# Recommendation model: a table's two half-precision sums added by TensorE in the accumulator's bank, and three pieces of a table for four

### What does this kernel compute?

```python
x = mlp(dense_x, bottom)                                  # 13 -> 512 -> 256 -> 64
pooled = vmap(lambda tab, ix: take(tab, ix, axis=0).sum(axis=1))(tables, indices)
                       # 26 tables of 12500 rows x 64, 20 lookups for each sample
Tcat = concatenate([x[:, None, :], transpose(pooled, (1, 0, 2))], axis=1)
Z = einsum('bim,bjm->bij', Tcat, Tcat)
R = concatenate([x, Z[:, li, lj]], axis=1)                # pairs below the diagonal
y = mlp(R, top, sigmoid_last=True)                        # 415 -> 512 -> 256 -> 1
```

### What was edited?

TensorE's bank now goes as a whole (128 partitions x 256) through one scaled copy on ScalarE to `scaled`. Two f32 matmuls with a constant matrix of ones and zeros (`adding`, made by GpSimd at the start) add its lower and upper halves in the unused half of the same bank, tile h on partitions 64h to 64h+63. VectorE places both tiles with one multiplication by a mask (`own_tile`). The table is cut in three pieces of 36, 34 and 28 rows where there were four of 28, 28, 28 and 14, and the slots of the steps are moved to match.

```diff
-PIECES = (28, 28, 28, 14)
+PIECES = (36, 34, 28)
...
-        lo_part = sb(ctx, "lo_part", [D, B])
-
-        y = lo_part[0:1, :]
+        scaled = sb(ctx, "scaled", [P, B])
+
+        adding = sb(ctx, "adding", [P, TILES, P])
+        own_tile = sb(ctx, "own_tile", [P, TILES, 1])
+
+        y = scaled[0:1, :]
...
+        pooled_ps = [bank[:, B:B + P] for bank in acc]
...
-        hi_slot = {3: 0, 6: 1, 8: 2, UNITS: 3}
-        lo_slot = {4: 0, 7: 1, UNITS: 2, UNITS + 1: 3}
-        second_hi_slot = {4: 0, 6: 1, 8: 2}
-        second_lo_slot = {5: 0, 7: 1}
+        hi_slot = {4: 0, 7: 1, UNITS: 2}
+        lo_slot = {5: 0, 8: 1, UNITS + 1: 2}
         assert all(slot > summed_slot[q] for slot, q in hi_slot.items()) and len(hi_slot) == len(lo_slot) == NP
         HI_BEFORE, LO_BEFORE = sum(s < UNITS for s in hi_slot), sum(s < UNITS for s in lo_slot)
 
         ONEHOT_LEAD = 3
         FIRST_PAIRS = (ONEHOT_LEAD + 1) // 2
 
-        abs_slot = {0: 0, 2: 1, 4: 2, 6: 3}
+        abs_slot = {2: 0, 4: 1, 6: 2}
         MAX_PIECE, MAX_TABLES = 1, 2
-        head_abs_after = {3: 2, 4: 3}
+        head_abs_after = {4: 2}
         HEAD_SPREAD_AFTER = 5
-        first_abs_slot = {0: (1, 2), 1: (1, 3), 3: (2, 0), 6: (2, 1), 7: (2, 2), 8: (2, 3)}
+        first_abs_slot = {0: (1, 2), 3: (2, 0), 5: (2, 1), 7: (2, 2)}
         DENSE_PERIOD, DENSE_SLOT = 2, 5
 
         ROWMAX, SPREAD, TOP, EXP, SCALE = BOUND_STEPS = range(5)
         second_table, third_table = (2, 4, 4, 4, 4), (9, 10, 11, 11, 11)
-        later_table = (7, 9, 10, 10, 11)
+        later_table = (8, 10, 11, 11, 12)
...
-        LO_TAKE_SLOT, POOL_SLOT = 1, 4
+        TAKE_SLOT, ADD_SLOT, POOL_SLOT = 1, 3, 4
...
-                sp.wait_ge(chunk_loaded[0][1], 16)
-                load_chunk(0, 3)
                 for q in range(NP):
-                    sp.wait_ge(chunk_loaded[q // 2][2 + q if q < 2 else q - 2], 16)
+                    sp.wait_ge(chunk_loaded[q // 2][(q + 1) % NP], 16)
...
-                        if q == 2 and t in written_after:
+                        if q == 1 and t in written_after:
...
+                nc.gpsimd.memset(adding[:, :, :], 0.0).then_inc(adding_ready, 1)
+                nc.gpsimd.memset(own_tile[:, :, :], 0.0).then_inc(adding_ready, 1)
+                pool.wait_ge(adding_ready, 2)
+                for h in range(TILES):
+                    nc.gpsimd.memset(own_tile[h * D:(h + 1) * D, h, :], 1.0).then_inc(adding_ready, 1)
+                    pool.wait_ge(adding_ready, 3 + 3 * h)
+                    own = adding[:, h, h * D:(h + 1) * D]
+                    for part in range(2):
+                        nc.gpsimd.affine_select(out=own, in_=own, compare_op=ALU.not_equal, fill=1.0,
+                                                base=-D * part, pattern=[[-1, D]],
+                                                channel_multiplier=1).then_inc(adding_ready, 1)
+                        pool.wait_ge(adding_ready, 4 + 3 * h + part)
...
-                        pe.wait_ge(pooled_done, TILES * (t - 1))
+                        pe.wait_ge(pooled_done, t - 1)
...
+
+                def add_parts(t):
+                    if t == 0:
+                        pe.wait_ge(adding_ready, 2 + 3 * TILES)
+                    pe.wait_ge(acc_taken, t + 1)
+                    for h in range(TILES):
+                        last = nc.tensor.matmul(pooled_ps[t % 2], adding[:, h, :], scaled[:, h * P:(h + 1) * P],
+                                                start=(h == 0), stop=(h == TILES - 1))
+                    last.then_inc(parts_added, 1)
...
+                        if t > 0 and u == ADD_SLOT:
+                            add_parts(t - 1)
...
-                for m, k in early_top[:before_slots]:
+                for m, k in early_top[:before_slots // 4]:
+                    first_top(m, k)
+                add_parts(C - 1)
+                for m, k in early_top[before_slots // 4:before_slots]:
...
-                def take_lo(t):
+                def take_acc(t):
                     if t > 0:
-                        act.wait_ge(pooled_done, TILES * t)
-                    nc.scalar.activation(lo_part[:, :], acc[t % 2][D:2 * D, 0:B], ACT.Copy,
-                                         scale=coef[D:2 * D, t, 1:2])._wait_ge(
-                        chunk_summed, NP * (t + 1)).then_inc(lo_taken, 1)
+                        act.wait_ge(parts_added, t)
+                    nc.scalar.activation(scaled[:, :], acc[t % 2][:, 0:B], ACT.Copy,
+                                         scale=coef[:, t, 1:2])._wait_ge(
+                        chunk_summed, NP * (t + 1)).then_inc(acc_taken, 1)
...
-                    act.wait_ge(pooled_done, TILES * p)
+                    act.wait_ge(pooled_done, p)
...
-                        if t + 1 < C and (hi_slot if t > 0 else second_hi_slot).get(u) in HI_ON_ACT:
-                            make_hi(t + 1, (hi_slot if t > 0 else second_hi_slot)[u])
+                        if t + 1 < C and hi_slot.get(u) in HI_ON_ACT:
+                            make_hi(t + 1, hi_slot[u])
                         if t == 0 and u in first_abs_slot:
                             sum_abs(*first_abs_slot[u])
                         if t > 0 and t + 2 < C and u in abs_slot:
                             sum_abs(t + 2, abs_slot[u])
                         if t == DENSE_PERIOD and u == DENSE_SLOT:
                             slot_dense()
-                        if t > 0 and u == LO_TAKE_SLOT:
-                            take_lo(t - 1)
+                        if t > 0 and u == TAKE_SLOT:
+                            take_acc(t - 1)
                         if u == BAG_SLOT_SLOT and t in bag_in:
                             slot_bag(bag_in[t])
                         if t in stage_in and u == SET_SLOT:
                             set_slots(t)
                         if (t, u) in copies_at:
                             stage_products(*copies_at[t, u])
-                take_lo(C - 1)
+                take_acc(C - 1)
...
-                    dve.wait_ge(lo_taken, t + 1)
+                    dve.wait_ge(parts_added, t + 1)
+                    if t == 0:
+                        dve.wait_ge(slots_zeroed, 1 + TILES)
 
                     if stages_multiplied(slot_of_counted[t]) > 0:
                         dve.wait_ge(grams_ready, 2 * stages_multiplied(slot_of_counted[t]))
-                    for h in range(TILES):
-                        s = slice(h * P, (h + 1) * P)
-                        nc.vector.scalar_tensor_tensor(
-                            newest_column(h, slot_of_counted[t]), acc[t % 2][0:D, s], coef[0:D, t, 1:2],
-                            lo_part[:, s], ALU.mult, ALU.add).then_inc(pooled_done, 1)
+                    k, i = place_in_stage[slot_of_counted[t]]
+                    whole = [P, TILES, P]
+                    tt(newest[:, :, :, k % 2, i], pooled_ps[t % 2].rearrange("p (a x) -> p a x", a=1).to_broadcast(whole),
+                       own_tile[:, :, :].to_broadcast(whole), ALU.mult).then_inc(pooled_done, 1)
...
-                        hi_at, lo_at = (hi_slot, lo_slot) if t > 0 else (second_hi_slot, second_lo_slot)
-                        if t + 1 < C and u in hi_at and hi_at[u] not in HI_ON_ACT:
-                            make_hi(t + 1, hi_at[u])
+                        if t + 1 < C and u in hi_slot and hi_slot[u] not in HI_ON_ACT:
+                            make_hi(t + 1, hi_slot[u])
                         if u + UNITS in lo_slot:
                             make_lo(t, lo_slot[u + UNITS])
-                        if t + 1 < C and u in lo_at:
-                            make_lo(t + 1, lo_at[u])
+                        if t + 1 < C and u in lo_slot:
+                            make_lo(t + 1, lo_slot[u])
```

More of the change, by code:

```diff
@@ L212, in build_program @@
         chunk_summed = sem("chunk_summed")
-        lo_taken = sem("lo_taken")
+        acc_taken = sem("acc_taken")
+        parts_added = sem("parts_added")
+        adding_ready = sem("adding_ready")
         pooled_done = sem("pooled_done")
```

### What did one profiled run look like?

How to read it: one execution, slowest core, us unless ns; L and a number is a source line. 1 busy time by engine, 2 the same in 40 slices (tenths; PEclk the granted TensorE clock), 3 DMA queues, 4 the chain that set the end, 5 groups by cost and what they waited for, 6 DMA issues and landing times.

```text
span 464.7 us, 11674 instructions; the slowest of 8 cores (459.3 to 464.7 us)
## 1 busy us (share of the span) xinstructions
PE 406.3 (87%) x4452; PEld 306.5 (66%) x4452; DVE 425.2 (92%) x630; ACT 420.3 (90%) x495; POOL 325.2 (70%) x176
## 2 busy tenths in 40 slices
PE   1888788799988878998899888999888999899997
PEld 1555566577766566766677666776656878667785
DVE  6799999999999999999999999999999999999350
ACT  3879999999998999999999999999999999997153
POOL 7008998898886978778677797878888766586000
PEclk9999999999999999999899998999998999999999
DMA  7886577566676764667757667676676673816000
GB/s 196 247 275 231 169 213 208 135 208 177 181 218 176 213 197 125 207 181 203 215 162 203 180 155 216 172 211 175 155 214 174 202 212 100 227 16 196 2 1 1
DMA packets 40788, 80.70 MB, mean 174 GB/s; under 512 B 28302, under 2 KB 28431, under 8 KB 40604
## 3 DMA queue, kind: packets, MB, share of 16 engines
q1 hardware_dynamic: 21276, 74.69, 49.5%
q0 software_dynamic: 19456, 5.25, 11.7%
HBM read 79.56 MB, written 0.36 MB: 172 GB/s over the span
## 4 chain that ended last, share of the span: by engine, by line
ACT 27%; DVE 25%; PE 21%; issue 20%; DMA 6%; SPq 0%; ACTq 0%; DVEq 0%
PE ps L596 12%; ACT absolute L752 11%; DVE parts L982 9%; ACT counts L743 9%; DMA raw_first<-counted 6%; DVE onehot_c L940 5%; DVE onehot_p L932 4%; DVE parts L973 4%; PE ps L582 2%; ACT parts L759 2%; PE ps L643 2%; PE ps L664 2%; ACT slots L793 2%; PE ps L655 2%; DVE newest L994 1%
## 5 line engine op out<-in xcount | busy, mean ns | idle before, releaser
L530 POOL DMA_INDIRECT rows<-table,look x160 | 316.7, 1979 | 99.8 <-issue 65.1
L596 PE MATMUL ps<-counts,parts 128*128 128x256 fp8e3 x2156 | 282.4, 278 | 0.5 <-ACT counts L743 0.5
L596 PEld LDWEIGHTS ps<-counts,parts 128*128 128x128 f16 x2156 | 195.0, 97 | 49.5 <-ACT counts L743 0.7
L743 ACT CAST counts<-ps 128x990 int32<-128x990 f32 (+1 forms) x198 | 220.3, 1145 | 5.5 <-PE ps L582 4.7
L582 PE MATMUL ps<-onehot_c,onehot_p 60*128 60x99 bf16 x1892 | 80.9, 212 | 38.4 <-ACT counts L743 26.1
L582 PEld LDWEIGHTS ps<-onehot_c,onehot_p 60*128 60x128 bf16 x1892 | 50.8, 97 | 74.5 <-ACT counts L743 48.0
L982 DVE SCALAR_TENSOR_TENSOR parts<-raw_last,coef,parts 128x1792 f16<-128x1792 f32 (+1 forms) x44 | 81.2, 1848 | 0.8 <-ACT parts L759 0.4
L932 DVE TENSOR_TENSOR onehot_p<-iota_by_lane,place 128x1280 bf16<-128x1280 bf16 (+1 forms) x110 | 81.2, 738 | 0.7
L982 DVE SCALAR_TENSOR_TENSOR parts<-raw_first,coef,parts 128x1792 f16<-128x1792 f32 (+1 forms) x44 | 81.3, 1847 | 0.6 <-ACT parts L759 0.2
L752 ACT ACTIVATE absolute<-raw_first 128x1792 bf16<-128x1792 f32 (+1 forms) x43 | 65.2, 1517 | 9.0 <-DMA raw_first<-counted 8.8
L940 DVE TENSOR_TENSOR onehot_c<-column_c,weighted_s 128x990 bf16<-128x990 bf16 (+1 forms) x110 | 66.7, 607 | 0.0
(11 more groups left out here) (62 smaller groups left out, 185.2 us busy)
## 6 DMA issues: line engine op xcount, KB each, us to landing
raw_first<-counted SPq DMA_DIRECT2D x33, 896.0 KB, 5.6
raw_last<-counted SPq DMA_DIRECT2D x33, 896.0 KB, 5.4
raw_first<-counted SPq DMA_DIRECT2D x11, 448.0 KB
raw_last<-counted SPq DMA_DIRECT2D x11, 448.0 KB, 4.6
rows<-table,look POOLq DMA_INDIRECT x160, 5.0
wt<-w_top SPq DMA_DIRECT2D x1, 1536.0 KB, 6.7
bottom_cols<-bottom_rest SPq DMA_DIRECT2D x1, 579.5 KB
wt<-w_top SPq DMA_DIRECT2D x1, 512.0 KB, 9.4
```

The lines of the kernel that those rows point to most:

```text
L530: nc.gpsimd.indirect_dma_start(rows[:, n % RING, l % SUMS, :], None, tables[n // TILES], bass.IndirectOffsetOnAxis(ap=look[:, n, l:l + 1]. ...
L596: mm = nc.tensor.matmul(acc[t % 2][:, 0:B], parts[:, j, :], count_bytes[t % 2][:, j % COLS, 0:B, j // COLS], start=(j == 0), stop=(j == SP ...
L743: nc.scalar.copy(counts[t % 2][:, :, u * UG * GS:(u * UG + g) * GS].rearrange("p c (g h s) -> p h g c s", h=HALVES, s=HS), unit_ps[n % 2][ ...
```

### How long did it take before?

| what | value |
|---|---|
| time, median of 3 runs | 465.87 us (465.3 to 466.43) |
| profiled execution, its own time | 466.27 us |
| span of its slowest core (of all: 459.3 to 464.7) | 464.7 us |
| TensorE busy | 406.3 us, 87% |
| VectorE (DVE) busy | 425.2 us, 92% |
| ScalarE (ACT) busy | 420.3 us, 90% |
| GpSimd (POOL) busy | 325.2 us, 70% |
| chain that ended last | ACT 27%, DVE 25%, PE 21%, issue 20%, DMA 6% |

### What happened to the run time?

The edit cost 2.5% of the run time.

The changed kernel takes 478.33 us (476.04 to 479.06, 4 runs) against 466.15 us (465.3 to 467.89, 4 runs) of the kernel before: ratio 1.0246, 95% interval 1.0208 to 1.0285. It is slower by 12.2 us. The profiled execution has a span of 473.3 us on its slowest core, 465.5 us on its fastest (before 464.7 and 459.3).

What follows compares the result with a forecast made beforehand. ScalarE was taken as the limit after the change: of 0.4 us saved a table, 0.3 counted over 21 tables, 6.3 us, head and tail zero. 465.9 - 6.3 = 459.6 us; predicted 459.5, range 455.5 to 464.5.

Steps and rivals of the forecast that it cites:

- ScalarE is then the limit: In the long middle part, ScalarE sets the pace after the change; it saves 0.4 us a table, 0.3 counted.
- What the change saves elsewhere: Over the tables of the middle part: 0.3 us saved on each of 21 tables, 6.3 us.
- ScalarE's work: ScalarE, per table: one absolute sum and its accumulator read less, 0.4 us saved.
- VectorE's by 12.4 us: VectorE, per table: one "hi" and one "lo" less, and one placement for two, together 0.7 us saved.
- the placing of the samples in `newest`: VectorE, per table: two placements of 443 ns become one of 0.5 us, a gain of 0.4 us.
- The fixed part of a "lo": VectorE, in each "lo": 0.23 us does not shrink with fewer rows.
- ScalarE's copy with all partitions: ScalarE's copy out of the bank: keeps its length with 128 partitions for 64.
- TensorE's additions: TensorE, slot 3: two f32 matmuls more, some 0.5 us, fitting into its slack.
- The rival that was named: TensorE waits for the copy every period, delaying ScalarE: 0.2 us a table beyond the savings, 470 us; chance of slower 0.10.
- Head and tail: Kernel's start and end: larger first piece, one absolute sum less, one addition more, one placement less; zero together, within 1 us.

### Why was the prediction wrong?

The prediction was 459.5 us, a gain of 6.3 us; measured were 478.33 us, 12.2 us slower than before.

**The main cause.** The step that failed was "ScalarE is then the limit": it took the time after the change from ScalarE's savings alone and put down nothing for GpSimd. The three pieces made the instructions longer in which VectorE makes "lo", the lower half-precision part of a table (2612 and 2485 ns for 2079). GpSimd's 160 indirect gathers got slower beside them (2132 ns each for 1979 on the slowest cores, 2151 for 1995 over all cores), and the chain of gathers, one behind the other, became the bound: VectorE waited 19.5 us for gathered rows at three of its eight sums of them. With all of the change but each "lo" cut in two instructions, the kernel took 462.92 us and a gather 1917 ns. With all of the change but 12 of 20 lookups gathered, it took 456.65 us.

The prediction named GpSimd nowhere. The page before showed it 70% busy, 316.7 us of it in 160 gathers, with another 99.8 us idle ahead of them, most of it (65.1 us) with no wait that the profile shows. 24.6 us of that idle time stood ahead of the first gather, so the chain from the first to the last was some 392 us on one engine, in a kernel of 466. I read "70%, and nobody waits for it" as slack.

**What the change saves elsewhere: right in kind, and by the medians too small in size.** Predicted were 0.3 us a table, 6.3 us. With 12 of 20 lookups gathered, the kernel before took 465.85 us and the changed one 456.65, so 9.2 us, 0.44 us a table over the same 21. The ratios give 7.5 us, and their interval, 3.9 to 10.9 us, holds the forecast too. ScalarE was busy 99.83 of 100 us there, so the limit forecast was the real one once the gathers were out of the way.

**The single terms.** ScalarE's work fell by 11.7 us, 0.53 a table over 22, for the 0.4 forecast; VectorE's by 12.4 us, 0.56 a table for 0.7. The term too large there is the placing of the samples in `newest`: put at 0.5 us, it took 623 ns in place of two of 443, a gain of 0.26 us for the 0.4 counted. The fixed part of a "lo", forecast at 0.23 us, came back almost exactly: two halves of 1411 ns against one of 2612 are 0.21 us. ScalarE's copy with all partitions took 496 ns, 472 before. TensorE's additions took 0.71 us in a period looked at, for the 0.5 forecast, with no idle time in front of them.

**The rival that was named**, TensorE standing still for ScalarE's copy in every period, did not happen. With TensorE adding and VectorE placing in one instruction, but four pieces as before, the kernel took 464.41 us, 0.4% less than the kernel before. With the three pieces alone it took 477.86 us, all of the loss.

**Head and tail.** I took them as zero together. The first copy out of the bank began at 57.1 us before and at 56.4 us after, the last at 438.8 and 447.0 us, on the slowest cores; from there to the end it is 25.9 and 26.3 us. So the head lost nothing, and the tail has 0.4 us of the 8.6 us between the two profiled spans; the rest came between them.

**What stays open.** That cutting "lo" in halves brings the gathers back to speed in this kernel is shown; the path by which it does is argued. The traces agree with a gather being held up while a long "lo" runs: the gathers with at least 1.6 us of "lo" beside them took 3533 ns with whole instructions and 2174 ns with halves. Whether the length of one instruction or the number of passages between them counts, and whether it is the two inputs of "lo" that matter, was not told apart. Nor is the cut all that counts: with 12 of 20 lookups a gather took 2108 ns in the kernel before and 2094 ns in the changed one. In the former 67 of 768 gathers had at least 1.6 us of "lo" beside them, against 56 of 1280 with all 20 lookups, so where the gathers fall in VectorE's program counts too.

### What carries over to other kernels?

An engine at 70% whose work is a serial chain with fixed deadlines on other engines is a bound in waiting: measure for each deadline how long its work had been done (here 4.5 to 23 us before the change), and count that as the slack, not the idle share. Merging two of VectorE's "lo" instructions saved about 0.2 us, but beside GpSimd's gathers the longer ones cost more than they saved: with all 20 lookups gathered, ones of up to 2.1 us left the gathers at 1958 to 1995 ns, ones of up to 2.6 us brought them to 2151 to 2183. When one change has two parts, forecast each with every engine's chain in view: here the adding gained about 2 us and the three pieces lost 11.9.

### What did the runs show of the hardware?

The duration of a GpSimd indirect gather, with the same 128 rows of 64 floats and all 20 lookups, depended on how VectorE's work was cut. In means over all 8 cores it was 1995 ns in the kernel before and 1958 ns with TensorE's adding but the four pieces ("lo" of at most 2.08 us), 2151 ns in the kernel after and 2183 ns with the three pieces alone ("lo" of up to 2.61 us), and 1939 ns with the same rows in halves of at most 1.41 us. Single cores lay within 1905 to 2045, 2126 to 2200 and 1915 to 1996 ns. With fewer and otherwise paced gathers (12 of 20 lookups) it was 2108 and 2094 ns with either cut, and in the kernel before with that cut 67 of 768 gathers lay beside at least 1.6 us of "lo", for 56 of 1280 with all of them: the place of the gathers in VectorE's program counts too.

The slow gathers are those beside a whole long "lo": 3081 to 3533 ns where at least 1.6 us of "lo" ran beside one, and 2174 ns with the same amount in halves. In part this is so because a longer gather meets more of any instruction; the comparison of whole with halved instructions is the better evidence.

Many gathers end at a fixed place in VectorE's program: over all 8 cores of the kernel after, 139 of 1280 ended during the placing, which reads one input from PSUM and one from SBUF and takes 3% of VectorE's time, all of them in its third eighth, 161 to 230 ns after its start. With "lo" in halves it was 117, again all in the third eighth.
